# Routed experts of layer 3: separate rings for rows and weights

### What does this kernel compute?

```python
def _L3_ffn_ref(x, Wr, W1s, b1s, W2s, b2s, W1p, b1p, W2p, b2p):
    B, S, D, F, E, K = (8, 1024, 128, 512, 8, 2)
    gelu = lambda t: jax.nn.gelu(t, approximate=False)
    shared = gelu(x @ W1s + b1s) @ W2s + b2s
    rw = jax.nn.softmax(x @ Wr, axis=-1)
    topw, topi = jax.lax.top_k(rw, K)
    topw = topw / jnp.sum(topw, axis=-1, keepdims=True)
    mask = jnp.sum(jax.nn.one_hot(topi, E, dtype=topw.dtype) * topw[..., None], axis=-2)
    h = gelu(jnp.einsum('bsd,edf->bsef', x, W1p) + b1p)
    priv = jnp.einsum('bsef,efd->bsed', h, W2p) + b2p
    routed = jnp.einsum('bsed,bse->bsd', priv, mask)
    return shared + routed
```

### What was edited?

The weights' ring becomes four deep and the rows get a ring of their own of seven. A slot of rows is filled again when its rows have been transposed and its slots worked out (`x_psum` and `slot`), a slot of weights still when the result has been added. In the queue the rows run three groups ahead of the weights: first the rows of groups 0 to 2, and then in turn the weights of group g and the rows of group g+3. The semaphores of the rows count by seven.

```diff
-    RING, YR = 3, 4
+    RING, ROWS, YR = 4, 7, 4
-    pk, xs = sb("pk", [PT, RING, PACK]), sb("xs", [PT, RING, GT, ROW])
+    pk, xs = sb("pk", [PT, RING, PACK]), sb("xs", [PT, ROWS, GT, ROW])
...
-    got_x = [st.enter_context(nc.semaphore(f"{tag}_got_x{k}")) for k in range(RING)]
+    got_x = [st.enter_context(nc.semaphore(f"{tag}_got_x{k}")) for k in range(ROWS)]
...
-                for g in range(GROUPS):
+                def load_rows(g):
+                    sp.reg_load(first_row, r.table[0:1, 1, g:g + 1])
+                    x = sp.snap(first_row, min_val=0, max_val=NE * CAP)
+                    if g >= ROWS:
+                        sp.wait_ge(s["slot"], g - ROWS + 1)
+                        sp.wait_ge(s["x_psum"], g - ROWS + 1)
+                    sp.dma_start(xs[:, g % ROWS, :, :], core.scratch.rows[bass.ds(x, GROUP), :]
+                                 .rearrange("(a p) c -> p a c", p=PT)).then_inc(got_x[g % ROWS], 16)
+
+                def load_weights(g):
                     sp.reg_load(expert, r.table[0:1, 0, g:g + 1])
-                    sp.reg_load(first_row, r.table[0:1, 1, g:g + 1])
                     e = sp.snap(expert, min_val=0, max_val=(NE - 1) * PT)
-                    x = sp.snap(first_row, min_val=0, max_val=NE * CAP)
                     if g >= RING:
                         sp.wait_ge(s["y"], g - RING + 1)
-                    sp.dma_start(xs[:, g % RING, :, :], core.scratch.rows[bass.ds(x, GROUP), :]
-                                 .rearrange("(a p) c -> p a c", p=PT)).then_inc(got_x[g % RING], 16)
                     sp.dma_start(pk[:, g % RING, :], pack_d[bass.ds(e, PT), :]).then_inc(got_w[g % RING], 16)
+
+                AHEAD = ROWS - RING
+                for g in range(AHEAD):
+                    load_rows(g)
+                for g in range(GROUPS):
+                    load_weights(g)
+                    if g + AHEAD < GROUPS:
+                        load_rows(g + AHEAD)
...
-                pe.wait_ge(got_x[g % RING], 16 * (g // RING + 1))
+                pe.wait_ge(got_x[g % ROWS], 16 * (g // ROWS + 1))
...
-                    last = nc.tensor.transpose(PS[:, g % 2, a * PT:(a + 1) * PT], xs[:, g % RING, a, 0:D], core.ident[:, :])
+                    last = nc.tensor.transpose(PS[:, g % 2, a * PT:(a + 1) * PT], xs[:, g % ROWS, a, 0:D], core.ident[:, :])
```

More of the change, by code:

```diff
@@ L2774, in slots @@
             def slots(g):
-                dve.wait_ge(got_x[g % RING], 16 * (g // RING + 1))
+                dve.wait_ge(got_x[g % ROWS], 16 * (g // ROWS + 1))
                 if g:
                     dve.wait_ge(s["slot"], g)
-                nc.vector.tensor_scalar(slot_f[:, 0, :], xs[:, g % RING, :, D + 1], r.eg[:, g:g + 1], float(B * N),
+                nc.vector.tensor_scalar(slot_f[:, 0, :], xs[:, g % ROWS, :, D + 1], r.eg[:, g:g + 1], float(B * N),
                                         ALU.not_equal, ALU.mult).then_inc(s["slot_a"], 1)
-                nc.vector.scalar_tensor_tensor(out=slot_f[:, 1, :], in0=xs[:, g % RING, :, D + 2], scalar=float(g * GROUP),
-                                               in1=xs[:, g % RING, :, D], op0=ALU.mult, op1=ALU.add).then_inc(s["slot_b"], 1)
+                nc.vector.scalar_tensor_tensor(out=slot_f[:, 1, :], in0=xs[:, g % ROWS, :, D + 2], scalar=float(g * GROUP),
+                                               in1=xs[:, g % ROWS, :, D], op0=ALU.mult, op1=ALU.add).then_inc(s["slot_b"], 1)
                 dve.wait_ge(s["slot_a"], g + 1)
```

### Where does the old version spend its time?

The page is one execution under the profiler, slowest core; times in us unless marked ns, Lnnn a source line. Parts: engine busy times, 40 slices in busy tenths (PEclk is TensorE's granted clock), DMA queues, the critical chain, the costliest instruction groups (busy, mean ns, idle before and its releaser), DMA issues. The chain is left out here.

```text
span 5826.1 us, 86145 instructions
## 1 busy us (share of the span) xinstructions
PE 4259.3 (73%) x25938; PEld 3244.5 (56%) x25938; DVE 3912.2 (67%) x18572; ACT 1856.0 (32%) x4781; POOL 720.5 (12%) x955
## 2 busy tenths in 40 slices
PE   6958888875997899888888888888860010675775
PEld 5746666653665788766666675656540010454564
DVE  6946666633786445487878788878879999344223
ACT  4634444322664455422222223323320000121232
POOL 1001111010000000011111110001010000146332
PEclk9979999988998999899989999999985555898998
DMA  1010000000000000000000000000000000001456
GB/s 35 1 33 1 1 1 1 1 2 9 1 1 25 22 1 1 1 1 1 1 1 1 1 1 1 1 1 1 1 1 0 0 1 0 1 28 45 152 166 190
DMA packets 84826, 107.57 MB, mean 18 GB/s; under 512 B 13064, under 2 KB 64912, under 8 KB 84368
## 3 DMA queue, kind: packets, MB, share of 16 engines
q1 hardware_dynamic: 75152, 82.89, 4.8%
q0 software_dynamic: 9216, 19.19, 0.9%
HBM read 78.68 MB, written 23.37 MB: 18 GB/s over the span
## 5 line engine op out<-in xcount | busy, mean ns | idle before, releaser
L2074 PE MATMUL PS<-xnT,l2f_w 128*128 128x512 f32 x1024 | 553.0, 666 | 0.0
L2079 PE MATMUL PS<-l2f_w,l2f_hT 128*128 128x128 f32 x4096 | 541.8, 289 | 7.0 <-DVE l2f_acc L2230 7.0
L2148 ACT ACTIVATE l2f_hT<-PS,l2f_b 128x512 f32<-128x512 f32 x512 | 351.3, 686 | 576.3 <-PE PS L2074 555.3
L2079 PEld LDWEIGHTS PS<-l2f_w,l2f_hT 128*128 128x128 f32 x4096 | 502.6, 201 | 7.5 <-issue 7.5
L3029 POOL TENSOR_TENSOR hh_scalars<-hh_scalars,hh_half 128x1 f32<-128x1 f32 x256 | 169.5, 662 | 1473.3 <-DVE hh_scalars L3040 1473.3
L1782 PE MATMUL PS<-l2g_hT,l2g_wih 128*128 128x128 f32 (+3 forms) x1152 | 304.6, 416 | 11.7 <-DVE l2g_hT L1918 11.7
L2074 PEld LDWEIGHTS PS<-xnT,l2f_w 128*128 128x128 f32 x1024 | 190.1, 207 | 138.2 <-issue 138.2
L1782 PEld LDWEIGHTS PS<-l2g_hT,l2g_wih 128*128 128x128 f32 x1152 | 220.0, 198 | 62.4 <-DVE l2g_hT L1918 19.8
L1838 ACT ACTIVATE l2g_gates<-PS,l2g_bias 128x128 f32<-128x128 f32 (+3 forms) x576 | 202.1, 424 | 157.6 <-PE PS L1788 120.3
L3003 PEld LDWEIGHTS PS<-ident,hh_v 128*128 128x128 f32 x768 | 114.0, 201 | 215.3 <-DVE hh_v L3056 202.9
L3003 PE MATMUL PS<-ident,hh_v 128*128 128x128 f32 x768 | 150.8, 308 | 98.0 <-DVE hh_v L3056 97.1
(11 more groups left out here) (689 smaller groups left out, 10790.0 us busy)
## 6 DMA issues: line engine op xcount, KB each, us to landing
l3f_pk<-L_ffn_pack_dram SPq DMA_DIRECT2D x71, 580.0 KB, 3.9
l3f_xs<-routed_rows SPq DMA_DIRECT2D x71, 132.0 KB, 2.2
l3f_yb<-routed_y SPq DMA_DIRECT2D x32, 256.0 KB, 4.4
l2f_w<-L_ffn_W_dram SPq DMA_DIRECT2D x16, 256.0 KB
out_dram<-x_resident SPq DMA_DIRECT2D x16, 256.0 KB, 4.4
l0f_inw<-L_ffn_hy_in_w_T_dram SPq DMA_DIRECT2D x1, 2336.0 KB, 8.4
routed_y<-l3f_y,l3f_slot POOLq DMA_INDIRECT x142, 3.5
routed_rows<-l3f_rows,l3f_at POOLq DMA_INDIRECT x128, 2.3
```

What stands on the lines that cost most here:

```text
L2074: nc.tensor.matmul(PS[:, 2 + k, :], w1[:, e, k * PT:(k + 1) * PT], core.xnT[:, :], start=True, stop=True).then_inc(s["h_psum"], 1)
L2079: last = nc.tensor.matmul(PS[:, e_bank(e), t * PT:(t + 1) * PT], hT[:, e % 2, k, t * PT:(t + 1) * PT], w2[:, e, k, :], start=(k == 0), sto ...
L2148: nc.scalar.activation(hT[:, e % 2, k, :], PS[:, 2 + k, :], ACT.Gelu, bias=b1[:, e, k:k + 1]).then_inc(s["gelu_done"], 1)
```

### How fast was the old version?

| | |
|---|---|
| time, median of 3 | 5820.2 us |
| profiled execution, its own time | 5827.95 us |
| span of the profiled execution | 5826.1 us |
| mean granted clock of TensorE | 0.882 |
| TensorE products busy over the span | 4259.3 us (73%) |
| VectorE busy over the span | 3912.2 us (67%) |
| rows of a group: issue to landing, median | 2.2 us |
| weights of a group: issue to landing, median | 3.9 us |

### Did it help?

New time over old: 0.9847, so faster.

The changed kernel takes 5728.6 us (median of 4 runs, 5724.59 to 5740.83) against 5821.17 us before (4 runs); ratio 0.9847, 95% interval 0.9828 to 0.9866. That is 92.6 us less, against a forecast of 58 us and a range that ended at 5746 us. The profiled execution spans 5729.6 us against 5826.1.

A forecast was written before the change was run, and what follows sets the result against it. The prediction took the loop from result through issue, landing, transposes and down product to result, about 5.0 us, as the bound. Between gains of 72 and 40 us it took 58 us net of the start: 5762 us, range 5746 to 5786.

The forecast's parts named there:

- Where the bound was: Routed experts' loop: rows and weights both wait for the group's result, a loop of about 5.0 us around.
- TensorE's own work: Routed experts' loop: 4.15 us of work and 1.01 us idle in a group; removing all idle time gives 72 us.
- The cap of 90%: A stage without transfers keeps TensorE 90% busy; at that share a group takes 4.60 us and the gain is 40 us.
- The weights' wait as a part of its own: Before the up product: 0.39 us idle read as waiting for weights, beside 0.74 us waiting for rows before the transposes.
- The start: At the loop's start three row transfers go ahead of the first weights, costing some 1 to 2 us once.
- a clock falling to 0.70: In the loop: granted clock falls from 1.00, 5.9 us a group, 55 us more, 5875 us; chance of slower 0.03.

### Why the forecast missed

**The main cause of the gain.** Before, the pace was set by one chain around each group, not by TensorE's work: the result of group g is added, only then are the rows of group g+3 issued, they land, are transposed, the down product of the next group follows, and its result is added. In the trace of before: result ready at 5602.05, issue at 5602.22, transposes at 5604.39 after the landing, down product at 5604.66, next result added from 5606.65 to 5607.07, 5.02 us around. The mean over the loop was 5.13 us a group. So that chain came around once in each group. The weights' chain is longer, 8.4 us by its parts (issue 0.2, landing 3.8, up product 1.73, transposes 0.22, down product 1.98, result 0.42), but comes around once in two groups, 4.2 us a group. After the change the rows of group g+3 leave behind the result of group g-4 instead of group g, so their chain has five groups to go around in, and the weights' has three (8.4 / 3 = 2.8 us a group, an estimate). TensorE then works without a gap, 3.70 us a group, and the loop of 70 steps falls from 358.9 to 259.2 us. That the slack is the cause was shown by runs: with nothing but the old common ring made four deep instead of three, the loop took 259.3 us; with nothing but the rows' slot freed after their transposes and slots instead of after the result, in the old ring of three, the rows left one group earlier and it took 303.4 us.

**Where the bound was: right.** The forecast said that both transfers hang on the result of the group and that this loop, not TensorE, sets the pace, and that rows and weights would then come in time. In the changed kernel no wait for either is left in the loop.

**TensorE's own work: wrong, and this made the gain too small.** The forecast took the busy time of the window, 80.44 us for 19.4 groups, as 4.15 us of work in a group and 1.01 us as idle, so at most 72 us to gain. The changed kernel shows 3.70 us of work, so 5.13 - 3.70 = 1.43 us in each step was to be had. This term set the range as well: with 72 us as the most to gain, it ended at 5746 us. The busy time of separated bursts counts each burst's tail, which in an unbroken stream lies under the next burst. These four lines of before show it, from the start of its own loop; once the first of them has started, TensorE waits for nothing (timeline, TensorE's lines):

```profile
5410.81 1.99 PE L2728 MATMUL PS<-l3f_xT,l3f_pk 128*128 128x256 f32 x8 [0.52 <-DVE l3f_xT L2772]
...
5412.64 0.38 PE L2719 MATMUL PS<-ident,l3f_xs 128*128 128x128 f32 x2
...
5412.86 1.95 PE L2739 MATMUL PS<-l3f_pk,l3f_hT 128*128 128x128 f32 x16
...
5414.65 1.89 PE L2728 MATMUL PS<-l3f_xT,l3f_pk 128*128 128x256 f32 x8
```

The up product is 1.99 us busy but the transposes start 1.83 us after it has started; they are 0.38 us busy but the down product starts 0.22 us after them; that is 1.95 us busy but the next up product starts 1.79 us after it. The changed kernel has nearly the same spacings in the turn shown above, 1.73, 0.22 and 1.78 us, together 3.73 us. Read by starts instead of by durations, the trace of before gives 1.83 + 0.22 + 1.79 = 3.84 us a group (from 5410 to 5415 us, at a granted clock of 0.94), and the forecast's own sum would have been 71 x (5.16 - 3.84) = 94 us, against 92.6 measured and 99.7 in the loop alone. The Trainium skill's page "Perfetto Trace Analysis", section "Identifying the Most-Contended Engine", says that the busy share of matrix products is not a good measure of how close TensorE is to its limit, and that the useful arithmetic as a share of the peak and the busy share of weight loads are to be used instead. For the weight loads this case agrees: they were busy 67.12 us of 100 before and 93.16 after, a ratio of 0.72, and the steps' ratio 3.70 / 5.13 is 0.72 too, while the products' busy time went from 80.44 to 100.

**The cap of 90%: wrong.** A stage without transfers, in which TensorE was 45.16 us of 50 busy, was taken as a sign that this loop couldn't be kept busier, which gave the low end of 40 us. That stage has its own waits: all 4.8 us of idle time in those 50 are waits for results of ScalarE and VectorE, 3.0 of them for one operation of ScalarE. The routed experts run at 100.00 us of 100. No number of the loop itself stood behind the cap. The sum was off as well: the forecast called 58 us, net of the start, the middle of 72 and 40, but the middle is 56, and with 1 to 2 us for the start about 54 are left, 5766 us. So 58 was a little nearer to the measured time by a slip.

**The weights' wait as a part of its own: wrong in its weight.** The forecast read 0.74 us for the rows and 0.39 us for the weights in one turn as two things to remove, though the sum didn't price them apart. With the weights alone one group earlier and the rows as before, the loop took 354.5 and 353.2 us in two runs instead of 358.9, so only 4.4 to 5.7 us. A late up product delays the transposes behind it, but these were waiting for rows anyway. Yet the weights are not idle ballast: with the rows alone early the loop fell only to 301.4 us, because then the weights' chain, two groups around and 8.8 us long in one pair of turns of its trace, binds: 4.31 us a group on average. Alone the two parts give 57.5 and about 5 us, together 99.7 us; the other 37 us need both.

**The start and the clock.** Three transfers of rows ahead of the first weights were to cost 1 to 2 us once. The first result comes 1.3 us later, but that isn't shown to be this cost: from the first issue of rows to the first result it is 15.3 us after and 14.3 before, and 15.7 in a kernel that differs from the one before only by a slot that is never used. The strongest way to a slower kernel, a clock falling to 0.70, didn't come: the granted clock stays 1.00 with TensorE busy throughout.

**What stays open.** The time moved by 92.6 us with the change and by 113 us with one ring of four, whose loop is the same to 0.1 us; the two were measured in different sets of runs, and the kernel before itself took 5821.17 us in one and 5835.61 in the other, which is 14 of the 20 us between them. Whether one is faster than the other outside the loop wasn't tried.

### What carries over to other kernels?

When a slot is filled again on the last use of its group, write down the whole chain from that release to the next one, with what stands ahead of it in the issuing queue, and divide its length by the groups it spans: the largest such quotient sets the pace, and the waits of the other chains cost little until it is gone. Read an engine's own work as the distance between starts in a stretch where nothing waits, not as busy time in a stretch full of gaps. Before building new rings, try one slot more, or an earlier release of the slot: here each was one small edit, and the first gave the whole gain in the loop.

### What was not expected of the hardware?

Rows landed later when they were issued behind weights, at the same load. The page's lines on the rows' transfers (KB each, median us from issue to landing), of the changed kernel and of the one with one ring of four:

```profile
l3f_xs<-routed_rows SPq DMA_DIRECT2D x71, 132.0 KB, 3.3
```

```profile
l3f_xs<-routed_rows SPq DMA_DIRECT2D x71, 132.0 KB, 2.4
```

Both kernels move about 231 GB/s in the loop. In the first the rows follow the weights in the queue by 0.93 us (5562.29 to 5563.22), in the second they go 0.57 us ahead of them. The kernel before, at 166 GB/s, issued rows first and had 2.2 us. In the two kernels in which only the rows leave earlier, by a ring of their own or by their release, they follow weights: 3.4 and 3.3 us, at about 200 GB/s. With the early issue the extra microsecond costs nothing here. How weights ahead of them delay the rows wasn't tried. The Trainium skill's page "DMA: Bandwidth & Descriptors", section "Anatomy of one DMA — SWDGE (gpsimd) path", puts the fixed part of a transfer issued from GpSimd at about 2.0 us whatever its size; these are issued from SyncE, and the fastest rows landed in 2.1 us, the fastest weights, over four times as large, in 3.3 us. A straight line through the two leaves about 1.7 us for no bytes at all (an estimate), which is near that figure, though the two transfers weren't measured apart.
